# Front of the cross attention: fewer warm-up products, folded keys in row groups of 64, the turn of z and one weight conversion put elsewhere

## The chip, the cores and the metric

The program runs on the 8 cores of one Trainium2 chip. Each core works alone: core c takes sequence c // 4 of the batch and writes 128 of its 512 rows; there is no exchange between cores. A core has TensorE (matrix products and transposes, results go to PSUM, eight banks of 2 KB a partition), VectorE and ScalarE (both read PSUM), GpSimd (SBUF only) and SyncE, which here only issues loads. Each engine runs its own list of instructions in order; semaphores tie the lists together. The metric is the device time of the slowest core.

## The reference, cut to what matters

A decoder of two layers. The change touches the cross attention of the first one, and the work just ahead of it:

```python
x = x + attn0(x)                       # 16 positions back; here only its gap form is needed
xn = layernorm(x)
q = xn @ Wq                            # 128 -> 16 heads of 64
k, v = split(context @ Wkv)            # 77 context rows, 96 -> 16 heads of 64
attn = softmax(where(mask, q @ k.T * 64 ** -0.5, -inf))
x = x + (attn @ v) @ Wo + bo           # 16 heads of 64 -> 128
# then: expert FFN (gelu, 8 experts and a shared one), delta-rule attention,
# a second cross attention, expert FFN (silu)
```

The kernel folds the weights around the context: the scores of head h are xn @ (Wq_h K_h^T), and the output is attn @ (V_h Wo_h). So it builds once a matrix of 128 rows and 16 x 77 columns ("folded keys") and one of 16 x 77 rows and 128 columns ("folded values").

## The kernel before, in words

**Stage A (up to about 20 us).** VectorE normalises x (line 1031 on: z, four tiles of 128 rows) and the other sequence, while TensorE runs 28 products of a zero tile (`keep_warm(W[0], 7)`; W is a table of such counts, W[23] and W[24] stand a little later). Then it transposes z (`turn(A, z)`: four 128 x 128 transposes, line 1389; ScalarE moves the result to xT, line 517), multiplies (1406), transposes the difference to the other sequence (`turn(AD, a_zo)`), and so on to line 1425, whose result VectorE adds and normalises again (`norm_twice`, line 1060 on: the new z).

**Folding (17 to 27 us).** TensorE: keys of the context (1420, 8 products of 77 columns, two heads each: head 2p on partitions 0 to 63, head 2p + 1 on 64 to 127); Wq transposed (1433); values transposed (1442); folded keys (1449); folded values (`b_out_values`, 1462, group 0 of three here). A product of 4-byte numbers shows as two passes in the trace. ScalarE moves each result from PSUM to SBUF. For the folded keys two heads share one product: b_kT holds head 2p in the upper and head 2p + 1 in the lower half of the partitions, each in its own 77 columns, and zeros elsewhere, which GpSimd writes at the start (line 421). So one product with all 128 rows and 154 columns gives both heads.

**Loop (28 to 62 us).** 8 units (a tile of 128 rows, 8 heads), in a pipeline of 11 steps i: TensorE scores (`b_scores(i)`), VectorE maximum (1086), ScalarE exp (600, 8 of 77 columns), VectorE sum (1092), GpSimd weighting (436), TensorE transposes (`b_turn_unit`, 1498) and projection (1534, `b_project`). Beside this, the expert weights are split into a high and a low half-precision part: ScalarE makes the high part (`high_c(e)`, 523), VectorE the low part (`split_c(e)`, 1067). In which step each stands is written out by hand: `for e in range(1, 3)`, `high_c(i + 2)` and the table BESIDE. Splitting e = 4 frees the first buffer for which SyncE has a later load (410).

After the loop come the tail normalisation, the turn of F and the expert stage, where TensorE is busy without a break for some 50 us.

The semaphore b_fold counts ScalarE's evictions of folded pieces; B_FOLD says from which count each kind starts.

## Time and profile before

| | |
|---|---|
| device time, median of 3 runs | 203.61 us (203.58 to 203.91) |
| the profiled execution's own time | 204.94 us |
| its span, slowest core (core 0) | 202.7 us |
| spans of the other cores | 200.4 to 201.6 us |
| busy in the span: TensorE, VectorE, ScalarE, GpSimd | 92%, 68%, 66%, 26% |
| chain that ended last: TensorE, VectorE, ScalarE | 74%, 14%, 5% |
| line 1395 (zero products that only keep TensorE busy) | 43.0 us in 171 products |

TensorE's 92% include the 43 us of line 1395, which compute nothing; the chain says on which stretches TensorE is waited for. The profiled execution is 1.33 us longer than the median of the three timed runs, and its slowest core is 1.1 us longer than the next one, so both are to be kept in mind when a sum is made in it. A transpose or product is modelled with its own latency, so rows of TensorE overlap; the distance from start to start is what it costs.

### The profile page before, as it was taken

The page shows a single profiled execution, that of the slowest core. Times are in us where ns is not written, and L with a number is a line of the kernel's source. Part 1 is how long each engine was busy: PE and PEld are TensorE (multiplying, and loading weights), DVE is VectorE, ACT ScalarE, POOL GpSimd, SP SyncE. Part 2 cuts the span into 40 slices and gives each one's busy share as a digit, 9 for nine tenths or more (in the row PEclk, how much of TensorE's full clock was granted, in tenths as well). Part 3 has the DMA queues.
Part 4 walks back from the last instruction along what each step waited for, and adds up shares of the span by engine and source line. Part 5 has one row for each costly group of instructions (what it writes and reads, how often), then busy time and mean ns, then how long its engine had stood idle before and what let it go on. Part 6 is the DMA issues. An engine that isn't in the chain of part 4 may idle for free.

```text
span 202.7 us, 5354 instructions; the slowest of 8 cores (200.4 to 202.7 us)
## 1 busy us (share of the span) xinstructions
PE 187.2 (92%) x2173; PEld 134.1 (66%) x2173; DVE 137.7 (68%) x402; ACT 132.9 (66%) x295; POOL 53.0 (26%) x52
## 2 busy tenths in 40 slices
PE   7999999798599999999999999889999998899891
PEld 2437967587495567677777865674987545749791
DVE  1915969769746489799999988897522355146974
ACT  2035969998821599998999997667354851506460
POOL 8400002243330000000041030420699535023371
PEclk9999999999969999999999999988999999999999
DMA  4999989303120000303039410000000000000000
GB/s 116 231 330 361 235 301 305 101 0 116 31 85 3 0 0 3 118 3 115 5 124 247 158 57 0 3 5 0 3 3 6 3 3 0 0 0 5 0 5 13
DMA packets 7376, 15.69 MB, mean 77 GB/s; under 512 B 1955, under 2 KB 4235, under 8 KB 7256
## 3 DMA queue, kind: packets, MB, share of 16 engines
q1 hardware_dynamic: 7352, 15.35, 25.2%
q8 instruction: 17, 0.28, 0.6%
q14 instruction: 7, 0.06, 0.1%
HBM read 15.28 MB, written 0.07 MB: 76 GB/s over the span
## 4 chain that ended last, share of the span: by engine, by line
PE 74%; DVE 14%; ACT 5%; issue 3%; POOL 2%; POOLq 0%; DVEq 0%; ACTq 0%
PE ps L1592 12%; PE ps L1579 12%; PE ps L1395 11%; PE ps L1690 5%; PE ps L1534 4%; PE ps L1490 3%; PE ps L1389 2%; PE ps L1498 2%; PE ps L1462 2%; PE ps L1675 2%; PE ps L1919 2%; PE ps L1767 1%; PE ps L1879 1%; PE ps L1892 1%; DVE hid L1363 1%
## 5 line engine op out<-in xcount | busy, mean ns | idle before, releaser
L1395 PE MATMUL ps<-warm 128*128 128x512 f16 (+1 forms) x171 | 43.0, 396 | 1.2 <-DVE warm L1024 1.2
L1395 PEld LDWEIGHTS ps<-warm 128*128 128x128 f16 x171 | 17.1, 104 | 19.3 <-issue 4.3
L1592 PEld LDWEIGHTS ps<-cwf,arena 128*128 128x128 f16 x432 | 24.8, 98 | 1.9
L649 ACT ACTIVATE hid<-ps,fb 128x512 f32<-128x512 f32 x36 | 24.0, 689 | 2.3 <-PE ps L1579 2.2
L1592 PE MATMUL ps<-cwf,arena 128*128 128x128 f16 x432 | 25.4, 219 | 0.0
L430 POOL TENSOR_TENSOR rt<-rt,minus_half 128x1 f32<-128x1 f32 (+2 forms) x9 | 8.6, 950 | 64.1 <-DVE rt L1145 46.5
L1128 DVE SCALAR_TENSOR_TENSOR arena<-hid,arena 128x512 f16<-128x512 f32 x36 | 23.2, 686 | 2.9 <-ACT arena L654 2.9
L1579 PE MATMUL ps<-arena,cwf 128*128 128x512 f16 x108 | 24.8, 379 | 0.0
L654 ACT ACTIVATE arena<-hid 128x512 f16<-128x512 f32 x36 | 21.8, 636 | 0.0
L436 POOL TENSOR_TENSOR arena<-arena,sm 128x616 f32<-128x616 f32 x8 | 9.7, 1216 | 39.7 <-DVE sm L1093 39.7
L1579 PEld LDWEIGHTS ps<-arena,cwf 128*128 128x128 f16 x108 | 10.3, 99 | 11.2
L600 ACT ACTIVATE arena<-ps,sm 128x77 f32<-128x77 f32 x64 | 15.0, 394 | 0.5 <-DVE sm L1086 0.5
L1534 PE MATMUL ps<-arena 128*128 128x128 f32 (+1 forms) x80 | 10.7, 287 | 2.4 <-DVE arena L1082 2.4
L1117 DVE SCALAR_TENSOR_TENSOR pre<-ps,comb,pre 128x128 f32<-128x128 f32 x40 | 11.7, 344 | 1.2 <-PE ps L1592 0.8
L489 POOL TENSOR_TENSOR arena<-arena 128x1152 f16<-128x1152 f32 x5 | 11.8, 2373 | 2.2 <-ACT arena L536 2.2
L1534 PEld LDWEIGHTS ps<-arena 128*128 128x128 f32 (+1 forms) x80 | 10.2, 201 | 3.1 <-DVE arena L1082 2.8
L1919 PE MATMUL ps<-hid,arena 128*128 128x128 f16 x162 | 10.5, 219 | 0.9 <-DVE hid L1363 0.9
L1490 PE MATMUL ps<-arena,xT 128*128 128x308 f32 x32 | 10.6, 421 | 0.0
L1919 PEld LDWEIGHTS ps<-hid,arena 128*128 128x128 f16 x162 | 9.4, 98 | 1.5 <-DVE hid L1363 1.2
L529 ACT ACTIVATE arena<-arena 128x1152 f16<-128x1152 f32 x9 | 10.4, 1155 | 0.0
L1086 DVE TENSOR_REDUCE sm<-ps 128x8 f32<-128x616 f32 x8 | 6.4, 796 | 5.3 <-PE ps L1490 5.2
L503 POOL TENSOR_TENSOR hid<-hid 128x384 f16<-128x384 f32 x8 | 7.2, 913 | 8.9 <-ACT hid L810 8.9
(292 smaller groups left out, 352.1 us busy)
## 6 DMA issues: line engine op xcount, KB each, us to landing
arena<-in_fw SPq DMA_DIRECT2D x9, 576.0 KB, 3.9
arena<-in_cw SPq DMA_DIRECT2D x5, 512.0 KB, 19.6
hid<-in_cw SPq DMA_DIRECT2D x4, 512.0 KB, 10.2
wx<-in_wxkv SPq DMA_DIRECT2D x1, 768.0 KB, 7.5
tabs<-in_tabs SPq DMA_DIRECT2D x1, 764.0 KB, 18.9
wx<-in_wxq SPq DMA_DIRECT2D x1, 512.0 KB, 8.5
wx<-in_wxo SPq DMA_DIRECT2D x1, 512.0 KB, 8.8
rows<-in_rows SPq DMA_DIRECT2D x1, 452.0 KB, 16.8
```

Of the source, the lines that this page charges most:

```text
L489: nc.gpsimd.tensor_tensor(fw[:, 1, e, :], f_stage[:, e % FSLOTS, :], fw[:, 0, e, :], ALU.subtract).then_inc(s("f_split_pool"), 1)
L600: ins = nc.scalar.activation(unit(u)[:, j, :], score_ps(u)[:, j // UC, j % UC, :], ACT.Exp, bias=per_head(u, B_MAX)[:, j:j + 1])
L649: nc.scalar.activation(hid[:, g % 2, c, :], ps[:, c, :], ACT.Gelu_apprx_tanh, bias=fb1[:, g, c:c + 1], scale=1.0 / (XS * WS)).then_inc(s(" ...
L654: nc.scalar.activation(hp[:, g % 2, 0, c - 1, :], hid[:, g % 2, c - 1, :], ACT.Copy, scale=HS).then_inc(s("c_high"), 1)
L1117: ins = nc.vector.scalar_tensor_tensor(pre[:, t, :], y, by, pre[:, t, :], ALU.mult, ALU.add)
L1128: nc.vector.scalar_tensor_tensor(hp[:, g % 2, 1, c, :], hid[:, g % 2, c, :], HS, hp[:, g % 2, 0, c, :], ALU.mult, ALU.subtract).then_inc(s ...
L1395: mm(ps[:, bank, at:at + w], warm[:, 0:128], warm[:, 0:w], start=start, stop=True, skip_group_check=not start)
L1490: ins = mm(ps[:, bank, 0:UC * CTX], xT[:, 128 * t:128 * t + 128], b_z[:, o:o + UC * CTX], start=False, stop=True, skip_group_check=True)
L1534: ins = mm(ps[:, Y_BANK[t], 0:128], b_pT[0:w, k, :], b_vo[0:w, k, :], start=(k == 0), stop=(k == XK - 1))
L1579: ins = mm(ps[:, c, :], cw[:, p, g, 128 * c:128 * c + 128], xs[:, q, :], start=(i == 0), stop=(i == 2))
L1592: ins = mm(ps[:, 4 + g % 2, 128 * t:128 * t + 128], hp[:, g % 2, p, c, 128 * t:128 * t + 128], cw[:, q, g, F0 + D * c:F0 + D * c + D], sta ...
L1919: ins = mm(ps[:, 2 + 2 * (g % 2) + up, P * c:P * c + P], fw[:, p, g, o:o + P], f_xs[:, q, :], start=(i == 0 and c == 0), stop=(i == 2), sk ...
```

## The change

Five things are done at once, all between the start and the end of the loop:

1. W[0] goes from 28 to 19, and W[23], behind the first turn, from 4 to 3.
2. b_kT keeps its two heads one above the other without zeros ([8, 77] in place of [8, 2, 77]). Each head's folded key is a product of its own, with 64 rows of the array (`tile_position=(0, 0)` or `(64, 0)`) and 77 columns; the two heads of a pair write to different banks. Eight products of 154 columns become sixteen of 77, the three evictions (`b_keys`, 462, 462 and 308 columns) four of 308. GpSimd's memset of b_kT goes.
3. `turn(X, z)` stands ahead of `b_out_values(0)` in TensorE's list, and ScalarE's eviction of it ahead of that of the folded values. `b_out_values(0)` now waits for all four evictions of folded keys, as it writes bank 3. The six zero products around the turn (W[1], W[2]) go.
4. `high_c(0)` leaves the place between the evictions of Wq and of the values, and stands behind the turn and the folded values; `high_c(e)` for e from 2 to 8 comes one step later, so that one stands in step i = 7, which had none.
5. `split_c(0)` leaves the place ahead of the loop and stands in step 0; each other but 4 and 5 comes later, and one stands in step i = 4, which had none.

```diff
-B_FOLD = {"k": 0, "qT": 2, "vT": 4, "z": 6, "vo": 9}
+B_FOLD = {"k": 0, "qT": 2, "vT": 4, "z": 6, "vo": 10}
-W = (28, 2, 4, 14, 8, 22, 4, 1, 19, ...
+W = (19, 2, 4, 14, 8, 22, 4, 1, 19, ...
-        b_kT = cut(XP, 2, CTX)
+        b_kT = cut(XP, CTX)
-            nc.gpsimd.memset(b_kT, 0.0).then_inc(s("b_zero"), 1)
...
-            high_c(0)
...
             def b_keys(g):
-                n = 2 * CTX * min(3, XP - 3 * g)
-                o = 6 * CTX * g
                 act.wait_ge(s("b_fold_ps"), B_FOLD["z"] + g + 1)
-                nc.scalar.activation(b_z[:, o:o + n], ps[:, g, 0:n], ACT.Copy, scale=XD ** -0.5).then_inc(s("b_fold"), 1)
+                half, k = divmod(g, 2)
+                nc.scalar.activation(b_z.rearrange("p (c k n) -> p c k n", k=2, n=CTX)[:, 4 * half:4 * half + 4, k, :],
+                                     ps[:, half + 2 * k, 0:4 * CTX].rearrange("p (c n) -> p c n", n=CTX), ACT.Copy,
+                                     scale=XD ** -0.5).then_inc(s("b_fold"), 1)
...
-            for g in range(3):
+            for g in range(4):
                 b_keys(g)
-            b_out_values(0)
...
             turn(X, "x_g", "x_b")
-            for e in range(1, 3):
+            b_out_values(0)
+            for e in range(2):
                 high_c(e)
...
-                if 1 <= i < NE - 2:
-                    high_c(i + 2)
+                if 1 <= i < NE - 1:
+                    high_c(i + 1)
...
-            split_c(0)
-            BESIDE = {0: 1, 1: 2, 3: 3, 5: 4, 7: 5}
+            BESIDE = {0: 0, 1: 1, 3: 2, 4: 3, 5: 4, 7: 5}
...
             pe.wait_ge(s("b_fold"), B_FOLD["qT"] + 2)
-            for g in range(3):
-                for p in range(3 * g, min(3 * g + 3, XP)):
-                    o = 2 * CTX * (p - 3 * g)
-                    ins = mm(ps[:, g, o:o + 2 * CTX], b_qT[:, p, :], b_kT[:, p, :, :].rearrange("p a k -> p (a k)"),
-                             start=True, stop=True)
-                ins.then_inc(s("b_fold_ps"), 1)
+            for g in range(2):
+                for p in range(4 * g, 4 * g + 4):
+                    for k in range(2):
+                        q, o = slice(XD * k, XD * k + XD), CTX * (p - 4 * g)
+                        ins = mm(ps[:, g + 2 * k, o:o + CTX], b_qT[q, p, :], b_kT[q, p, :], start=True, stop=True,
+                                 tile_position=(XD * k, 0))
+                        if p == 4 * g + 3:
+                            ins.then_inc(s("b_fold_ps"), 1)
...
+            turn(X, z)
             need(pe, "wxo")
+            pe.wait_ge(s("b_fold"), B_FOLD["z"] + 4)
             b_out_values(0)
-            keep_warm(W[1], 6)
-            turn(X, z)
-            keep_warm(W[2], 7)
             pe.wait_ge(s("xT_ready"), X + 1)
```

**TensorE, from the second half of the transposed values to the first scores, before.** arena holds b_qT, b_kT, b_z and the values; wx holds the weights; warm is the zero tile.

```order
L1442 MATMUL ps<-ctxT,wx 128x77 [waits b_fold]
L1442 MATMUL ps<-ctxT,wx 128x77 x3
L1449 MATMUL ps<-arena 128x154 [waits b_fold]
L1449 MATMUL ps<-arena 128x154 x7
L1462 MATMUL ps<-wx,arena 128x128 [waits b_fold,in_wxo]
L1462 MATMUL ps<-wx,arena 128x128 x6
L1395 MATMUL ps<-warm 128x512 x2
L1389 MATMUL ps<-ident,z 128x128 [waits z_ready] x4
L1395 MATMUL ps<-warm 128x512 x4
L1487 MATMUL ps<-mask_b,ident_b 128x308 [waits b_fold,b_mask,xT_ready]
```

After:

```order
L1440 MATMUL ps<-ctxT,wx 128x77 [waits b_fold]
L1440 MATMUL ps<-ctxT,wx 128x77 x3
L1448 MATMUL ps<-arena 128x77 [waits b_fold]
L1448 MATMUL ps<-arena 128x77 x15
L1387 MATMUL ps<-ident,z 128x128 [waits z_ready] x4
L1462 MATMUL ps<-wx,arena 128x128 [waits b_fold,in_wxo]
L1462 MATMUL ps<-wx,arena 128x128 x6
L1486 MATMUL ps<-mask_b,ident_b 128x308 [waits b_fold,b_mask,xT_ready]
```

The eight products of 154 columns have become sixteen of 77; the four transposes stand right behind them and the folded values behind these, with nothing between them and the first scores (1486).

**ScalarE, from the eviction of transposed Wq to the first exp, before.** cwf holds the split expert weights, in_stage0 is the load of the first one.

```order
L567 ACTIVATE arena<-ps 128x512 [waits b_fold_ps] x2
L523 ACTIVATE cwf<-hid 128x1024 [waits in_stage0]
L574 ACTIVATE arena<-ps 64x4x77 [waits b_fold_ps]
L574 ACTIVATE arena<-ps 64x4x77
L574 ACTIVATE arena<-ps 64x4x77 [waits b_fold_ps]
L574 ACTIVATE arena<-ps 64x4x77
L583 ACTIVATE arena<-ps 128x462 [waits b_fold_ps] x2
L583 ACTIVATE arena<-ps 128x308 [waits b_fold_ps]
L588 ACTIVATE arena<-ps 128x512 [waits b_fold_ps]
L517 ACTIVATE xT<-ps,cols 128x512 [waits turned]
L523 ACTIVATE cwf<-hid 128x1024 [waits in_stage1]
L523 ACTIVATE cwf<-hid 128x1024 [waits in_stage2]
```

After:

```order
L566 ACTIVATE arena<-ps 128x512 [waits b_fold_ps] x2
L572 ACTIVATE arena<-ps 64x4x77 [waits b_fold_ps]
L572 ACTIVATE arena<-ps 64x4x77
L572 ACTIVATE arena<-ps 64x4x77 [waits b_fold_ps]
L572 ACTIVATE arena<-ps 64x4x77
L580 ACTIVATE arena<-ps 128x4x77 [waits b_fold_ps] x4
L516 ACTIVATE xT<-ps,cols 128x512 [waits turned]
L587 ACTIVATE arena<-ps 128x512 [waits b_fold_ps]
L522 ACTIVATE cwf<-hid 128x1024 [waits in_stage0]
L522 ACTIVATE cwf<-hid 128x1024 [waits in_stage1]
L598 ACTIVATE arena<-ps,sm 128x77 [waits b_max]
```

The conversion of in_stage0 has moved from ahead of the values' four evictions to behind the turn (516) and the folded values (587), where two conversions stand as before, of 0 and 1 in place of 1 and 2.

**VectorE, loop steps 3 (its last row) to 5, before.** sm holds maxima and sums; a TENSOR_REDUCE from ps is a maximum, one from arena a sum.

```order
L1093 RECIPROCAL sm<-sm 128x8 [waits dve_chain]
L1082 COPY arena<-ps 128x512 [waits b_turn_ps]
L1086 TENSOR_REDUCE sm<-ps 128x8 [waits b_sc]
L1092 TENSOR_REDUCE sm<-arena 128x8 [waits b_exp]
L1093 RECIPROCAL sm<-sm 128x8 [waits dve_chain]
L1086 TENSOR_REDUCE sm<-ps 128x8 [waits b_sc]
L1067 SCALAR_TENSOR_TENSOR cwf<-arena,cwf 128x1024 [waits c_whigh]
```

After:

```order
L1080 COPY arena<-ps 128x512 [waits b_turn_ps]
L1084 TENSOR_REDUCE sm<-ps 128x8 [waits b_sc]
L1066 SCALAR_TENSOR_TENSOR cwf<-hid,cwf 128x1024 [waits c_whigh]
L1090 TENSOR_REDUCE sm<-arena 128x8 [waits b_exp]
L1091 RECIPROCAL sm<-sm 128x8 [waits dve_chain]
L1084 TENSOR_REDUCE sm<-ps 128x8 [waits b_sc]
L1066 SCALAR_TENSOR_TENSOR cwf<-arena,cwf 128x1024 [waits c_whigh]
```

Between the maximum of step 4 and the sum of unit 3 a low part (1066) has come in.

## Rows read from the trace of the kernel before

**Rows 1.** The cores: span and granted TensorE clock
```profile
core 0: 202.7 us, clock 0.983
...
core 5: 201.5 us, clock 0.990
core 6: 200.4 us, clock 0.995
```

**Rows 2.** The chain of waits, core 0: start us, us, what
```profile
1.19 8.29 PE ps L1395 x28
...
10.02 0.79 ACT xT L517
...
10.94 1.10 PE ps L1406 x2
...
20.88 1.75 PE ps L1442 x16
22.63 2.15 PE ps L1449 x16
24.77 1.56 PE ps L1462 x14
...
26.77 0.44 PE ps L1389 x4
27.20 0.86 PE ps L1395 x4
...
28.07 0.31 PE ps L1487
```

**Rows 3.** TensorE, its first transposes, core 0
```profile
9.32 0.60 PE L1389 MATMUL ps<-ident,z 128*128 128x128 f32 x4
```

**Rows 4.** VectorE in order of time, core 0: start, us, line, operation
```profile
7.12 1.10 DVE L894 TENSOR_SCALAR z<-res,bn,rt 128x128 f32<-128x128 f32 x4
...
9.57 0.69 DVE L1040 TENSOR_TENSOR arena<-z,arena 128x512 f32<-128x512 f32 x1
...
23.98 1.12 DVE L894 TENSOR_SCALAR z<-pre,bn,rt 128x128 f32<-128x128 f32 x4
...
38.46 1.22 DVE L1067 SCALAR_TENSOR_TENSOR cwf<-hid,cwf 128x1024 f16<-128x1024 f32 x1
...
42.29 0.80 DVE L1092 TENSOR_REDUCE sm<-arena 128x8 f32<-128x616 f32 x1 [0.41 <-ACT arena L600]
```

**Rows 5.** Core 5, TensorE's and VectorE's first rows in order of time
```profile
9.79 0.60 PE L1389 MATMUL ps<-ident,z 128*128 128x128 f32 x4
...
6.63 1.11 DVE L894 TENSOR_SCALAR z<-res,bn,rt 128x128 f32<-128x128 f32 x4
```

**Rows 6.** Core 6, TensorE: its first transposes
```profile
10.14 0.60 PE L1389 MATMUL ps<-ident,z 128*128 128x128 f32 x4
```

**Rows 7.** ScalarE in order of time, core 0
```profile
21.45 1.06 ACT L523 ACTIVATE cwf<-hid 128x1024 f16<-128x1024 f32 x1
22.40 1.73 ACT L574 ACTIVATE arena<-ps 64x308 f32<-64x308 f32 x4
...
30.42 1.83 ACT L600 ACTIVATE arena<-ps,sm 128x77 f32<-128x77 f32 x8 [0.51 <-DVE sm L1086]
```

**Rows 8.** TensorE from 163.0 us, core 0: products with 64 rows and 128 columns
```profile
163.25 0.71 PE L1860 MATMUL ps<-wdo,wx 64*128 64x128 f32 x8
163.90 0.49 PE L1868 MATMUL ps<-rows,ident 128*128 128x128 f32 x2
```

**Rows 9.** TensorE in the attention loop, core 0
```profile
45.93 0.31 PE L1487 MATMUL ps<-mask_b,ident_b 128*128 128x308 bf16 x1 [0.39 <-ACT arena L600]
...
55.61 2.04 PE L1534 MATMUL ps<-arena 128*128 128x128 f32 x12 [2.17 <-DVE arena L1082]
```

**Rows 10.** GpSimd in the attention loop, core 0
```profile
43.40 1.21 POOL L436 TENSOR_TENSOR arena<-arena,sm 128x616 f32<-128x616 f32 x1 [1.49 <-DVE sm L1093]
```

**Rows 11.** Stretch, TensorE busy, granted clock, DMA; core 0
```profile
58.00:60.00 2.00, 2.00 (x11) 0.50 0.00 0
```

More of the change, by code:

```diff
@@ L55 @@
 XZ = XW + 2 * CTX - P
-B_FOLD = {"k": 0, "qT": 2, "vT": 4, "z": 6, "vo": 9}
+B_FOLD = {"k": 0, "qT": 2, "vT": 4, "z": 6, "vo": 10}
 KQ = HT + 1
 KB = GH * GK + GH
-W = (28, 2, 4, 14, 8, 22, 4, 1, 19, 3, 3, 12, 8, 3, 17, 3, 0, 5, 2, 0, 3, 2, 4, 4, 3)
+W = (19, 2, 4, 14, 8, 22, 4, 1, 19, 3, 3, 12, 8, 3, 17, 3, 0, 5, 2, 0, 3, 2, 4, 3, 3)
 XS, WS, HS = 2.0 ** 10, 2.0 ** 6, 2.0 ** 4
@@ L554, in _ @@
             nc.scalar.activation(a_v, ps[:, 3, :], ACT.Identity, bias=col("a_bv")).then_inc(s("a_v"), 1)
-            act.wait_ge(s("b_zero"), 2)
+            act.wait_ge(s("b_zero"), 1)
             for g in range(2):
@@ L561, in _ @@
                     ins = nc.scalar.activation(
-                        b_kT[q, 4 * g:4 * g + 4, k, :],
+                        b_kT[q, 4 * g:4 * g + 4, :],
                         ps[q, 6 + g, 0:4 * CTX].rearrange("p (c n) -> p c n", c=4), ACT.Copy)
@@ L1478, in b_scores @@
                     pe.wait_ge(s("b_mask"), 1)
-                    pe.wait_ge(s("b_fold"), B_FOLD["z"] + 3)
+                    pe.wait_ge(s("b_fold"), B_FOLD["z"] + 4)
                 if u == 1:
```

## The prediction, made before the changed kernel was run

> **What bounds the kernel now.** I read the spans of the cores first, then the chain of waits, then each engine in order of time around the places of the chain. The spans [rows 1]: 202.7 us in the slowest core, 201.5 and 200.4 in two others, so what a core loses to its own clock matters as much as a microsecond of work. The chain up to 28 us is almost all TensorE: zero products from 1.19 to 9.48 [rows 2], then transposes, products and folding without a hole. But two stretches of it wait for nothing that computes. VectorE has the four tiles of z ready at 7.12 + 1.10 = 8.22 [rows 4]; TensorE takes them up at 9.32 [rows 3], since its 28 zero products aren't done. And the second z is ready at 23.98 + 1.12 = 25.10 [rows 4], while TensorE turns it at about 26.6 (26.77 in the chain), behind the folded values and two zero products; the scores start at 28.07 [rows 2]. These two places decide, and all behind the first scores (the loop, the expert stage) then starts earlier by what they give, as its engines wait for one another and not for a load.
>
> **Part 1, the warm-up.** A zero product costs 0.86 / 4 = 0.215 us at the full clock [rows 2]. Nine fewer are 1.94 us: TensorE comes to the transposes at 9.32 - 1.94 = 7.38. Then VectorE is late: the last tile is there at 8.22, and with 0.04 for the signal (the trace's gaps of this kind are 0.02 to 0.05) the last transpose starts at 8.26. ScalarE began 10.02 - 9.32 = 0.70 after the first of four, at 0.44 / 4 = 0.11 each (the chain's turn at 26.77), so 0.37 after the last: 8.63 in place of 10.02. Gain 1.39, and the product on xT starts at 10.94 - 1.39 = 9.55. The zero product taken out behind the turn only fills this wait. Next the other transposes need VectorE's difference, ready at 9.57 + 0.69 = 10.26 [rows 4]; TensorE comes to them at 9.55 + 0.94 = 10.49, so 0.2 us is left and 1.39 holds. In core 5 TensorE started the turn at 9.79 and VectorE is ready at 6.63 + 1.11 = 7.74 [rows 5]: there the whole 1.94 is gained. Bounds: 0.9 (x lands half a microsecond later than here, TensorE waits) and 1.94.
>
> **Part 2, from the transposed values to the scores.** All minus 1.39: the folded keys start at 22.63 - 1.39 = 21.24. Their price is the one number that the trace doesn't hold. 77 columns with all rows cost 1.75 / 16 = 0.109 us a pass (line 1442) [rows 2], so 32 passes one behind the other are 3.5 us (upper bound; before: 16 passes, 2.15). The nearest row has what the change asks for, 64 rows in alternate halves: 8 passes at 163.25, the next product at 163.90 [rows 8], 0.65 in all, 0.081 a pass with entry and exit counted. The last of them ends at 163.25 + 0.71 = 163.96, and one is modelled with 0.27 like the transposes, so the eighth starts at 163.69, seven steps of 0.063 behind the first. I take this row: 32 x 0.063 = 2.0, end at 23.2. With 0.081 for all it would be 2.6.
>
> The Trainium skill (TensorE: Matmul & The Clock Gate, section LDWEIGHTS) says that a weight load costs by its columns whatever its rows, an estimate of 128 / 1.2 = 107 ns each: 32 loads would be 3.4 us. The same page (Part 3, The mechanism) lets a load overlap products of another row group only. Here the two passes of one product share a group and only the next product changes it. Rows 8 show this very pattern at half the price, so the trace speaks for the overlap; the first rule alone is the rival B.
>
> ScalarE: without `high_c(0)` (0.95 us from 21.45 to 22.40 [rows 7]) the values' four evictions run at 20.4 to 22.1. A piece of 308 columns takes 1.73 / 4 = 0.43 [rows 7]; four for the folded keys. The first half of the products is ready at about 22.3, so two pieces are done at 23.2, the other two at 24.1. The new z is ready at 25.10 - 1.39 = 23.71, its last transpose starts at 23.75, ScalarE moves it from 24.12 to 24.90. TensorE's folded values wait for the fourth eviction, 24.1, and take 1.56 [rows 2]: the scores start at 25.66 (xT has long been there). 28.07 - 25.66 = 2.41, of it 1.39 from part 1 and 1.02 from here. So the six zero products (0.43 + 0.86) were worth about what goes, and the wait that takes their place is that for the fourth eviction. Bounds for this part: 25.5 at best (evictions of 0.35), and with 3.5 us of products the chain 24.73, 25.6, 27.2: then only 0.87 of gain in all.
>
> **Part 3, conversions.** Before the first exp ScalarE has now the folded values' eviction and two conversions, 0.55 + 2 x 0.95 = 2.45 behind the first scores, where exp started 30.42 - 28.07 = 2.35 behind them [rows 7]: 0.1 late, and the next thing that it does waits for TensorE anyway. VectorE: in step 0 the part of 0 stands where that of 1 stood. In step 4 one is new, 1.13 us (the row at 38.46, less its overlap) [rows 4]; the sum there waited 0.41 for exp [rows 4], so it is 0.7 late, and with it GpSimd's weighting (43.40 [rows 10]) and the six transposes behind. Behind these TensorE waited 0.39 for another exp [rows 9]; 0.3 is left, and ahead of the next point of the chain VectorE has work of its own (maximum 5, part 4). Cost 0; without that cover 0.3. In step 7 ScalarE has one more conversion (0.95): exp of unit 7 ends about 0.95 later, of which 0.7 lies beside VectorE's other sums and copies; GpSimd ends 0.27 later. TensorE takes these transposes behind four others and a wait of 2.17 [rows 9], so 0 in a core where its clock falls there, 0.27 in one where not. GpSimd's missing memset frees nothing: it waits for VectorE afterwards. Loads: no issue on SyncE's queue moves, only their order in time; the first one that waits for a split (e = 4) keeps its step.
>
> **Sum.** Core 0: 1.39 + 1.02 = 2.4, own time 204.94 - 2.4 = 202.5. The three timed runs are at 203.61, 1.33 lower than the profiled execution, about what core 0 is above core 5 [rows 1]. A slowest core like core 5 gains 1.94 + 1.02 = 3.0 less up to 0.27. I take 2.6 from the median: 201.0 us, likeliest range 200.4 to 201.6.
>
> **The clock.** With TensorE idle for 2.17 us ahead of 55.61 [rows 9], core 0's clock stands at 0.50 (1.2 GHz) in the stretch from 58 to 60 us [rows 11]. Core 6 has no such fall. From its first transposes core 5 needs 201.5 - 9.79 = 191.7, core 6 200.4 - 10.14 = 190.3 [rows 1, 5, 6]: a fall costs 1.4. The idle stretch stays as long, and starts 2.4 to 3 us earlier; which cores it meets can change, but with eight of them one is likely met, as before.
>
> **Rivals.**
> A. As forecast, 66%: 201.0.
> B. The row groups don't overlap (32 passes at 0.109): gain 0.87 in core 0, 1.4 in one like core 5. For it speaks that a product's two passes share their group, against it rows 8. 202.5. 12%.
> C. TensorE's clock falls once more in the slowest core, in front (the transposes now wait one by one between 7.4 and 8.3, and zero products are gone at three places) or at both places of the loop's end: 201.0 + 1.4 = 202.4. For it: less fill; against: no wait there is longer than 0.9, and the fall that the trace shows came behind 2.17. 12%.
> D. Slower: each change of row group empties the array. Rows 8 leave 0.65 - 8 x 0.055 = 0.2 for one entry and exit, if passes overlap fully (half of 0.109); if each of the sixteen products paid it, folding takes 16 x (0.22 + 0.2) = 6.7 us, ends at 27.9, and the scores start at 30.4: 2.3 later than now, 206.0. It turns from gain to loss above 4.4 us for the 32 passes (0.136 each). Against it: rows 8 have four products in alternate halves and pay once. The Trainium skill (TensorEngine Tiling, Key Properties) says that a change of the tiling mode drains the array, one of the tile alone doesn't; by that rule too it is paid once, not sixteen times. 4%.
> E. No core is met by the fall at the loop's end, or all gain 3.0: 199.7. 6%.
>
> **Numbers.** The range holding 8 in 10 reaches from 200.1 (into E) to 202.6 (B and C in). From 0.2% (0.4 us, what a measurement of this kernel can tell) on it counts as a difference: faster are A, E, nearly all of B and C, 0.93; within 0.2% 0.03; slower 0.04.
>
> **What would show it.** In the changed trace of core 0: the first transposes from about 7.4 with waits for VectorE, ScalarE at 8.6 (right if x lands as here). The folded keys in about 2.0 us (2.6 is still A, 3.5 is B, above 4.4 D), four evictions ending about 0.9 behind them, folded values waiting for ScalarE and not for TensorE, first scores at 25.7, first exp 2.5 behind. From there to the end each core's distance as before, but for its clock. The forecast is wrong if the first scores lie behind 26.7, or if the loop from the first scores to the first transposes of F is over 0.5 us longer at the same clock.

## The result, and the profile after

The changed kernel takes 202.0 us (median of six runs, 200.97 to 202.79) where the kernel before, beside it, takes 203.88 (203.58 to 204.29): 0.9884 of it, 95% interval 0.9851 to 0.9917. Timed a second time, on another chip with the last group of experiments, it took 201.89 us against 205.13, 0.9842 (0.9811 to 0.9873). So 1.2 to 1.6% less; 2.4 and 3.2 us by the ratios. The forecast was 201.0 us and 200.1 to 202.6. (The ratios leave out executions over 1.5% above the kernel's fastest, or with half of the chip slowed: six of twelve each in runs 2 and 5 below, whose medians are of all, and two of run 9's seven, among them its profiled one.)

The profiled execution's own time is 202.79 us (before: 204.94). Its cores, to be held against [rows 1]:

```profile
core 0: 197.3 us, clock 0.995
core 1: 200.2 us, clock 0.976
...
core 6: 197.3 us, clock 0.994
core 7: 200.6 us, clock 0.976
```

Core 0 is 5.4 us shorter than in [rows 1] and core 6 3.1, but the slowest core, now core 7, only 2.1 shorter than the slowest before. The spread between the cores has grown from 2.3 to 3.3 us, and what spreads them is the clock.

**The front, core 0.** TensorE in order of time (start us, us, line, out<-in, count, and in brackets the idle time before and what ended it):

```profile
1.19 5.82 PE L1393 MATMUL ps<-warm 128*128 128x512 f16 x19 [1.19 <-DVE warm L1023]
7.23 1.00 PE L1387 MATMUL ps<-ident,z 128*128 128x128 f32 x4 [0.23 <-DVE z L893]
8.07 0.81 PE L1393 MATMUL ps<-warm 128*128 128x512 f16 x3
9.32 1.12 PE L1404 MATMUL ps<-xT,wa 128*128 128x512 f32 x2 [0.44 <-DMA wa<-in_wa]
...
20.97 2.01 PE L1448 MATMUL ps<-arena 64*128 64x77 f32 x32
22.91 0.98 PE L1387 MATMUL ps<-ident,z 128*128 128x128 f32 x4
23.86 1.80 PE L1462 MATMUL ps<-wx,arena 128*128 128x128 f32 x14
25.49 0.30 PE L1486 MATMUL ps<-mask_b,ident_b 128*128 128x308 bf16 x1
```

Counts here and below are of passes, two for each product of 4-byte numbers. The transposes now wait for VectorE and take 1.00 us where they took 0.60 [rows 3]. The folded keys' 32 passes take 2.01 us, the new transposes stand ahead of the folded values, and the first scores start at 25.49 where they started at 28.07 [rows 2]. ScalarE in the same stretch:

```profile
22.11 1.64 ACT L580 ACTIVATE arena<-ps 128x308 f32<-128x308 f32 x4 [0.18 <-PE ps L1448]
23.92 0.78 ACT L516 ACTIVATE xT<-ps,cols 128x512 f32<-128x512 f32 x1 [0.17 <-PE ps L1387]
25.69 0.60 ACT L587 ACTIVATE arena<-ps 128x512 f32<-128x512 f32 x1 [0.99 <-PE ps L1462]
26.18 1.99 ACT L522 ACTIVATE cwf<-hid 128x1024 f16<-128x1024 f32 x2
28.08 1.82 ACT L598 ACTIVATE arena<-ps,sm 128x77 f32<-128x77 f32 x8
```

The four evictions are done at 22.11 + 1.64 = 23.75. The folded values still wait for the last of them. Their first weight load (PEld is TensorE's engine for loads), here and then in core 0 of run 3 below, whose last eviction ends at 23.33:

```profile
23.82 1.64 PEld L1462 LDWEIGHTS ps<-wx,arena 128*128 128x128 f32 x14
...
23.40 1.64 PEld L1460 LDWEIGHTS ps<-wx,arena 128*128 128x128 f32 x14
```

Both stand 0.07 us behind the end of the last eviction, and so they do in all eight cores of either kernel. In the changed kernel this load comes 0.13 us behind the end of the last transpose's own, in run 3 0.01 to 0.03. The first exp stands 2.59 behind the first scores (before: 2.35).

**All cores.** One core says little where each has its own clock, so here are the medians over the eight cores of a profiled execution. "Loop" is the time from the first scores to the first transposes of F behind it, read in each core (us).

```
                                  before    after
first transposes of z              9.69      7.64
first scores                      28.44     25.63
loop, cores whose clock holds     36.24     36.61 to 36.67
loop, cores whose clock falls     37.46     37.45 to 37.77
from there to the end            135.45    135.32
```

The front gives 2.8 us, the loop takes 0.4 back where the clock holds (in two cores before, in three after) and 0 to 0.3 where it falls, and the median behind it doesn't change.

### The profile page after: what moved, and what is told of

The parts are those of the page before. It is cut to its first block, busy times and chain, and to the rows that moved or that the text cites. A ratio compares the mean times of both kernels' runs of the same rounds, so it can differ in the third digit from the quotient of the medians.

```text
span 200.6 us, 5354 instructions; the slowest of 8 cores (197.3 to 200.6 us)
## 1 busy us (share of the span) xinstructions
PE 184.8 (92%) x2173; PEld 132.5 (66%) x2173; DVE 137.7 (69%) x402; ACT 133.4 (67%) x296; POOL 52.0 (26%) x51
## 4 chain that ended last, share of the span: by engine, by line
PE 74%; DVE 14%; ACT 5%; issue 3%; POOL 2%; POOLq 0%; DVEq 0%; ACTq 0%
PE ps L1591 12%; PE ps L1578 12%; PE ps L1393 10%; PE ps L1689 5%; PE ps L1533 4%; PE ps L1489 3%; PE ps L1387 2%; PE ps L1497 2%; PE ps L1462 2%; PE ps L1674 2%; PE ps L1918 2%; PE ps L1766 1%; PE ps L1891 1%; PE ps L1878 1%; DVE hid L1361 1%
## 5 line engine op out<-in xcount | busy, mean ns | idle before, releaser
L1393 PE MATMUL ps<-warm 128*128 128x512 f16 (+1 forms) x155 | 40.0, 404 | 1.2 <-DVE warm L1023 1.2
L1393 PEld LDWEIGHTS ps<-warm 128*128 128x128 f16 x155 | 15.8, 106 | 18.4 <-issue 5.4
```

Of the source, the lines that this page charges most:

```text
L1393: mm(ps[:, bank, at:at + w], warm[:, 0:128], warm[:, 0:w], start=start, stop=True, skip_group_check=not start)
```

## What the loop takes back

TensorE, ScalarE and VectorE of the changed kernel at the loop's end, core 0, whose clock holds there:

```profile
53.02 1.60 PE L1533 MATMUL ps<-arena 128*128 128x128 f32 x12 [2.17 <-DVE arena L1080]
55.70 0.88 PE L1497 MATMUL ps<-ident,arena 128*128 128x128 f32 x6 [0.64 <-POOL arena L435]
...
50.17 1.11 ACT L522 ACTIVATE cwf<-arena 128x1024 f16<-128x1024 f32 x1
...
51.38 1.90 ACT L598 ACTIVATE arena<-ps,sm 128x77 f32<-128x77 f32 x8
...
53.31 0.80 DVE L1090 TENSOR_REDUCE sm<-arena 128x8 f32<-128x616 f32 x1 [0.35 <-ACT arena L598]
```

and the same two TensorE rows before, core 6:

```profile
56.43 1.60 PE L1534 MATMUL ps<-arena 128*128 128x128 f32 x12 [2.17 <-DVE arena L1082]
58.66 0.94 PE L1498 MATMUL ps<-ident,arena 128*128 128x128 f32 x6 [0.18 <-POOL arena L436]
```

The ninth conversion (50.17) pushes the last exp back; VectorE's sum waits 0.35 us for it, GpSimd's weighting is late with the sum, and TensorE's last six transposes wait 0.64 where they waited 0.18.

## The experiments

The time is that of the slowest core, and which one that is changes from execution to execution. So the table has, beside the ratio, the median span of a core (all eight cores of the timed executions) and the median of the slowest ones. Both are of the executions that the ratios take. The median core of the kernel before is at 201.0 or 201.1 us on each of the three chips of the runs.

```
kernel                         ratio (95%)            median core   slowest core (median)
before                         1                      201.0-201.1   202.4-203.2
after, first time              0.9884 (.9851-.9917)   198.55        199.85
after, second time             0.9842 (.9811-.9873)   198.65        199.75
1 warm-up only                 0.9918 (.9886-.9951)   199.55        200.7
2 warm-up put back             1.0019 (.9982-1.0055)  200.2         202.7
3 whole rows                   0.9895 (.9860-.9930)   198.45        200.45
4 conversions put back         0.9885 (.9857-.9913)   199.0         200.2
5 ten tiny products            1.0000 (.9959-1.0040)  199.6         202.75
6 last conversion later        0.9836 (.9802-.9870)   198.65        199.9
7 gap filled                   0.9830 (.9792-.9867)   198.1         200.1
8 warm-up back, fewer          0.9911 (.9881-.9941)   199.7         201.5
9 gap filled, conv. later      0.9768 (.9741-.9795)   197.5         198.1
10 both gaps                   0.9785 (.9760-.9809)   197.6         198.4
11 gap filled, whole rows      0.9805 (.9774-.9837)   197.25        198.55
```

Runs 1 to 4 shared a chip (before 204.72 us), 5 to 8 another (205.46), 9 to 11 and the second time of the changed kernel a third (205.13). The changed kernel's own two ratios lie 0.4% apart, so ratios from different chips compare only so far.

**1. The warm-up alone**: the kernel before with nine zero products fewer ahead of z, and one fewer behind the turn.

```diff
-W = (28, 2, 4, ..., 4, 4, 3)
+W = (19, 2, 4, ..., 4, 3, 3)
```

> The kernel before with the two warm-up counts of the changed one (28 to 19, 4 to 3) and nothing else. My theory (the front is one chain, TensorE's start sets it): the first transposes run when VectorE's z is ready, 1.4 us earlier in a core whose clock rises early, 1.9 in one where it rises late; the first scores follow as before, at about 26.7 us; in all 203.9 - 1.7 = 202.2, ratio 0.992. Rival (the fall of TensorE's clock decides): the front is earlier, but the slowest core loses it again at half clock, so the ratio is 0.997 or above though the scores start at 26.7.

Measured 202.96 us, 0.9918. First transposes at 7.65, first scores at 26.50 (medians of the cores), loop 36.25 in seven cores, as before where the clock holds: 1.9 us earlier at the scores, 1.5 in the median core. The expectation of 0.992 was met. That is part 1 by itself; the other parts then have 0.9 to 1.0 us in the median core.

**2. The warm-up put back**: the changed kernel with the 28 and the 4.

```diff
-W = (19, 2, 4, ..., 4, 3, 3)
+W = (28, 2, 4, ..., 4, 4, 3)
```

> The changed kernel with the warm-up counts of before (28 and 4). My theory: the second part stands by itself, the first scores start at about 27.0 us in a core like core 0 of before (28.07 less 1.0), 203.9 - 1.0 + 0.1 to 0.3 in the loop = 203.1, ratio 0.996. With e1 it sums up to what the whole change gives. Rival: the two are not additive, since the later z hides the folding: then e2 alone gives nothing (ratio 1.000) or all (0.990).

Measured 206.78 us (before: 204.72), 1.0019 in the comparison, where 0.996 was expected: no gain is left, though its first scores (27.50) are 0.9 us earlier than before and no core's clock falls in the loop (36.6 in all eight). Six of the eight cores lose time in one place, 100 us later. TensorE of core 5, its stretch from 130 to 132 us (the third number from the end is the granted clock), and the one instruction packet of that stretch (queue: packets, MB, share of 16 engines over 126.5 to 126.6 us):

```profile
126.42 1.24 PE L1644 MATMUL ps<-wx 32*32 32x32 f32 x122 [0.26 <-ACT wx L686]
129.01 0.32 PE L1644 MATMUL ps<-wx 32*32 32x32 f32 x6 [1.35 <-issue]
129.53 3.62 PE L1651 MATMUL ps<-wd,xT 128*128 128x256 f32 x8
...
130.00:132.00 2.00, 2.00 (x6) 1.64 (x5) 1.83 (x7) 1.30 (x4) 1.16 (x2) 0.50 0.00 0
...
q8 instruction: 1, 0.02, 56.2%
```

Six passes before the end of 128 small ones that take 10 ns each, TensorE stands still for 1.35 us (0.87 to 0.94 in the other five) and waits for nothing that the profile shows. Behind it the clock is at 0.50, 1.2 GHz: the eight passes that follow take 3.62 us (3.26 to 3.62 in the six cores) in place of 2.05.

**3. Whole rows**: the changed kernel with the folded keys as before (one product of 154 columns a pair, three evictions), all else changed.

```diff
-                    for k in range(2):
-                        q, o = slice(XD * k, XD * k + XD), CTX * (p - 4 * g)
-                        ins = mm(ps[:, g + 2 * k, o:o + CTX], b_qT[q, p, :], b_kT[q, p, :], ..., tile_position=(XD * k, 0))
+                    o = 2 * CTX * (p - 3 * g)
+                    ins = mm(ps[:, g, o:o + 2 * CTX], b_qT[:, p, :], b_kT[:, p, :, :].rearrange("p a k -> p (a k)"), ...)
```

> The changed kernel, but the folded keys as before: eight products of 154 columns over all rows with zeros, three evictions, GpSimd's memset back; the turn stays ahead, the warm-up short. My theory: the folding took 2.15 us against 2.0, and three evictions end as early as four (first scores at 25.7 or 25.8), so the time is that of the changed kernel within 0.2 us: the row groups are not what gains. Rival: they are; without them the scores start 0.4 us or more later and the ratio is 0.2% or more above the changed kernel's (0.988).

Measured 202.71 us, 0.9895. Core 0:

```profile
20.56 2.31 PE L1447 MATMUL ps<-arena 128*128 128x154 f32 x16
22.70 0.87 PE L1387 MATMUL ps<-ident,z 128*128 128x128 f32 x4
23.43 1.80 PE L1460 MATMUL ps<-wx,arena 128*128 128x128 f32 x14
25.07 0.30 PE L1484 MATMUL ps<-mask_b,ident_b 128*128 128x308 bf16 x1
```

From the folded keys' start to the first scores it is 4.51 us here and 4.52 with row groups (25.49 - 20.97). The 0.2 us that the row groups save are spent again at once: half by transposes that wait for z a tile at a time (0.98 in place of 0.87), half by the folded values' wait for the fourth eviction. The row groups gain nothing here; what gained in part 2 was the turn put ahead of the folded values with the six zero products gone, two edits that no run takes apart, and the conversion moved out of the front (run 4). Run 11 says it once more.

**4. The conversions put back** to their places before the change.

```diff
+            high_c(0)
...
-                if 1 <= i < NE - 1:
-                    high_c(i + 1)
+                if 1 <= i < NE - 2:
+                    high_c(i + 2)
...
-            BESIDE = {0: 0, 1: 1, 3: 2, 4: 3, 5: 4, 7: 5}
+            split_c(0)
+            BESIDE = {0: 1, 1: 2, 3: 3, 5: 4, 7: 5}
```

> The changed kernel with all weight conversions where before had them (e = 0 ahead of the values' evictions, e + 2 in the loop, the low parts as before). My theory: ScalarE is 0.95 us later with the values' evictions and 0.5 us later with the fourth eviction of folded keys, so the first scores start 0.5 us later than in the changed kernel (26.0 to 26.3), and the loop is 0.1 to 0.4 shorter: 0.1 to 0.4 us slower than the changed kernel in all. Rival 1: the move is worth its full 0.95. Rival 2: the extra conversion in step 7 costs as much as the move gives, and this one is as fast or faster.

Measured 202.27 us, 0.9885. The scores start 0.2 to 0.5 us later (26.09), as expected: the folded values wait for a later fourth eviction, and the loop is 36.24 again where the clock holds: there part 3 takes back in the loop what it gives in front. Where the clock falls the loop is as long with either placing (37.45 to 37.9), and the front's gain stays; so the median core is 0.35 to 0.55 us longer (199.0) than the changed kernel's and run 3's. The time doesn't show it: its ratio is that of run 3 within the intervals.

**5. Ten tiny products**: to tell a fixed place in TensorE's instruction list from the warm-up itself, the changed kernel with ten zero products of 8 columns added near 64 us, as many as run 2 has more.

```diff
             keep_warm(W[4], 6)
+            keep_warm(10, 6, 8)
```

> The changed kernel with ten zero products of 8 columns added behind those ahead of the expert stage (under 0.6 us of work, in a stretch where TensorE fills time). The question is why e2 lost what its earlier scores had gained: its trace has TensorE waiting 0.9 to 1.35 us for nothing that the profile shows in the middle of the 128 small products at 128.6 us, six before their end, and the clock falling behind that in six cores. The kernel before has such a wait ten products later, of 0.2 to 0.4; e2 has ten products more ahead of it. Theory: the wait belongs to a fixed place in TensorE's list of instructions (the next block of instructions isn't there yet), so ten more products move it into the run of small ones here too: wait of 0.9 or more at that place, clock falls behind it, time 2 to 4 us above the changed kernel (ratio about 1.000). Rival: the wait in e2 came from its clock or the moment in time; then this kernel is within 0.5 us of the changed one (0.988 to 0.991).

Measured 206.75 us, 1.0000. The front is untouched (first scores 25.84), and the wait of run 2 is back at the very same product, here in core 0:

```profile
128.48 0.26 PE L1645 MATMUL ps<-wx 32*32 32x32 f32 x6 [0.89 <-issue]
128.67 0.33 PE L1649 MATMUL ps<-ident,arena 128*128 128x128 f32 x1
128.84 2.94 PE L1652 MATMUL ps<-wd,xT 128*128 128x256 f32 x8
```

In this profile it is one core of eight, but in the executions of the ratio 35% of the cores have a mean clock below 0.984 (8 and 10% in the changed kernel's two timings), and the slowest is at 202.75 us in place of 199.9. So ten of the cheapest instructions cost all that the change gives. The place goes by count. Counted in the traces, it is the same in every kernel: wherever a core has a wait of 0.15 us or more without a releaser between 120 and 136 us, it stands behind TensorE's pass number 1098, in 47 cores of the profiled executions. In the changed kernel that is behind the third of the eight long ones (`wd,xT` in the rows); ten instructions more put it 3 + 1 (a transpose) + 6 = 10 places earlier, six before the small ones' end. Ten fewer (run 1, against the kernel before, whose wait is at three of eight too, as the change takes 16 zero products of one pass away and adds 16 passes) put it behind the fifth of the 32 that follow, 5 + 5 = 10 later, and sixteen fewer (run 3) behind the eleventh. Run 1, core 1, and run 3, core 6:

```profile
129.65 0.34 PE L1661 MATMUL ps<-wx 32*32 32x32 f32 x27 [0.20 <-issue]
```

```profile
129.61 0.32 PE L1658 MATMUL ps<-wx 32*32 32x32 f32 x21 [0.15 <-issue]
```

**6. The last conversion later**: the ninth weight converted behind the last exp.

```diff
-                if 1 <= i < NE - 1:
+                if 1 <= i < NE - 2:
                     high_c(i + 1)
+                if i == UNITS:
+                    high_c(NE - 1)
```

> The changed kernel with the ninth conversion (e = 8) behind the last exp in place of ahead of it. In cores without a fall of the clock the loop lasts 33.15 us from the first scores to the zero products at its end, against 32.78 before and in e1 and e4. Theory: this conversion ahead of exp 7 makes the 0.37; here the loop is 32.8 again where the clock stays, and 34.0 or so where it falls; 0.0 to 0.3 us faster than the changed kernel, hardly to be told in the total. Rival: the low part put into step 4 makes it; then 33.15 stays.

Measured 202.0 us, 0.9836. Core 0:

```profile
53.09 1.60 PE L1535 MATMUL ps<-arena 128*128 128x128 f32 x12 [2.17 <-DVE arena L1082]
55.33 0.93 PE L1499 MATMUL ps<-ident,arena 128*128 128x128 f32 x6 [0.19 <-POOL arena L435]
```

The 0.64 is 0.19 again, the loop 36.24 in six cores and 37.47 in the two whose clock falls. This conversion alone makes the loop's 0.37 us. The median core (198.65) doesn't show it. In the timed executions 27 of 40 cores have a mean clock below 0.992; that falls in the loop hide the gain there is likely, but not shown.

**7. The gap filled**: two zero products with four-byte operands in the wait of 2.17 us at the loop's end (three more of them stand for eleven short ones behind the loop, so that TensorE's count of passes changes by one only).

```diff
+            def keep_long(n, bank):
+                for _ in range(n):
+                    mm(ps[:, bank, 0:512], warm32[:, 0:128], warm32.unsqueeze(1).to_broadcast([P, 2, 256]),
+                       start=True, stop=True)
...
+                    if k == 4 and t == 2:
+                        pe.wait_ge(s("b_exp"), UNITS - 1)
+                        keep_long(2, 0)
                     if k == 4:
                         pe.wait_ge(s("b_pT_dve"), t + 1)
```

> The changed kernel with TensorE's idle stretch at the loop's end (2.2 us, behind the first eight passes of the third projection) filled by two zero products of 4-byte numbers on bank 0 (four passes, 1.8 us), and one TensorE instruction fewer in the zero products at the loop's end, so that the list is as long as before within one. Theory: the fall of the clock there (five of eight cores in the changed kernel, 33.15 against 34.0 to 34.3 us of loop) goes in all cores, the slowest core gains 0.9 to 1.1: 201.0 to 201.3, ratio 0.984. Rival 1: the clock falls somewhere else instead (about 130 us), ratio 0.988 as now. Rival 2: the passes delay the projection and cost as much as the clock gives.

Measured 202.21 us, 0.9830. No core's clock falls in the loop, 36.6 us in all eight; the median core gains 0.5. In the ten profiled executions without this filling 35 of 80 cores fall in the loop, though none of run 2's and one each of run 1's and run 8's. The slowest core does not gain (200.1): in the profiled execution cores 5 and 7 fall later, between 132 and 136 us.

**8. The warm-up back, with fewer instructions elsewhere**: run 2 with eleven of TensorE's instructions fewer (`warm32` products for short ones at three places).

```diff
-            keep_warm(W[3], 5)
-            keep_warm(W[4], 6)
+            keep_warm(3, 5)
+            keep_long(3, 5)
...
+            keep_long(2, 6)
...
-                    keep_warm(W[22], 6)
+                    keep_long(1, 6)
```

> The kernel e2 (the change with the warm-up counts of before) with eleven TensorE instructions fewer, by zero products of 4-byte numbers (two passes of twice the length) in place of zero products of 2-byte ones at the loop's start, its end and ahead of the expert stage; the filled time is the same within 0.3 us. Theory of the fixed place: the wait in the small products goes (it falls behind them, 0.2 to 0.4 long), and the turn and the folded keys show their own worth: first scores at 27.2 to 27.9 as in e2, total 203.9 - 1.0 + 0.37 (loop) = 203.3, ratio 0.996 to 0.997. Rival: e2's loss is that of the late front; then it stays at 1.000 or above.

Measured 203.59 us, 0.9911: the wait has moved out of the small products (0.16 to 0.39 us, behind the fourth of the eight long ones, in seven cores), and run 2's kernel then gains 0.9%. That is the price of the place: 1.1% between two kernels with the same front, on two chips. It gains more than the 0.3 to 0.4% expected. The expectation took the loop 0.37 us longer; but seven of its eight cores hold their clock there, at 36.6 us, where six of eight had 37.46 before.

**9. Gap filled and last conversion later**, both edits together.

> The changed kernel with two long zero products in the loop's last wait (as in the run that filled the gap) and the ninth expert weight converted behind the last exp instead of before it. Theory (a fall at the loop's end costs 0.9 to 1.2 us, and the ninth conversion ahead of exp 7 costs 0.37 us in a core without a fall): no core falls in the loop and the loop takes 32.8 us in place of 33.15 in all cores; cores that don't fall later end near 197.3. The time is set by a core with the second fall, 199.5 to 200 us, so 201.6 to 202.0 us and 0.980 to 0.984 of before. Rival (what the loop loses is given back in a wait behind it, so that only falls count): the loop is 32.8 but every core ends where it did with the gap filled alone, 197.3 to 198.1 without the second fall.

Measured 200.23 us, 0.9768: 0.8% below the changed kernel on the same chip, the lowest of all, and below the 0.980 to 0.984 expected. The intervals don't touch. Its loop is 36.24 in every core, and the median core is 0.6 below run 7's, on another chip; so the loop's gain isn't given back behind it, as the rival had it. In five of its seven executions no core's mean clock is below 0.993 and the slowest core is at 198.1 (median). In the profiled one, 203.78 us, the second fall is there all the same: the clock of core 4 stands at 0.50 from 128 to 136 us, that of core 7 from 132 to 134. Its loop's end, core 3, whose clock holds:

```profile
52.83 1.60 PE L1546 MATMUL ps<-arena 128*128 128x128 f32 x12 [0.45 <-DVE arena L1082]
55.06 0.93 PE L1507 MATMUL ps<-ident,arena 128*128 128x128 f32 x6 [0.19 <-POOL arena L435]
```

**10. Both gaps**: run 9 with two zero products more ahead of the 20 products on `spread`.

```diff
+            keep_warm(2, 6)
             pe.wait_ge(s("d_vsilu"), 1)
```

> As the run before it, with two zero products of 512 columns more (0.43 us) between the transposition of the shared keys and the 20 products on `spread`, where TensorE waits 0.32 to 0.62 us for ScalarE. Theory (the second fall is brought on by the idle time ahead of these products, about 0.6 us there and 0.3 of an instruction wait a microsecond earlier): the granted clock stays at 1.00 from 130 to 142 us in all cores, no core is over 198.5 us, and the time is 199.8 to 200.8 us, 0.973 to 0.978 of before; it would then be faster than both kernels by over 1 us. Rival (the fall comes whatever stands in this gap, by the chip's other load): cores still fall between 130 and 142 us and lose 1.7 us there, the slowest is at 199.5 to 200.2, the time within 0.2% of the run before it. A third way: the zero products delay the 20 products by 0.1 us where the wait was 0.32, so cores without a fall end up to 0.1 later.

Measured 200.56 us, 0.9785. Core 3, and the clock of the stretch behind:

```profile
128.74 0.60 PE L1395 MATMUL ps<-warm 128*128 128x512 f16 x2
129.46 2.87 PE L1689 MATMUL ps<-e_kv,spread 77*128 77x144 f32 x20
...
134.00:142.00 8.00, 8.00 (x173) 6.32 (x171) 6.10 (x18) 4.52 (x17) 3.50 (x4) 1.00 0.01 2
```

From 126 to 140 us the clock holds in all cores of the profiled execution, as the theory wanted, but in most executions it held in run 9 too, and the time is not below run 9's. The run doesn't tell the theory from its rival; what sets off the second fall stays open.

**11. Run 9 with whole rows.**

> As the run with the gap filled and the last conversion later, but with the folded keys in one product of 154 columns a pair as before the change (all 128 rows, half of them zeros, three evictions). Theory (the row groups' products are shorter, 2.0 us in place of 2.15, but their four evictions end as late as the three, so the row groups give nothing): scores within 0.3 us of the run with them, the time within 0.2% of it. Rival (the row groups carry part of the gain): 0.3 to 0.6 us slower. It also has 16 of TensorE's instructions fewer ahead of the expert stage, so the wait without a releaser should stand behind the eleventh of the 32 small products that follow the long ones, 0.1 to 0.25 us long, in place of behind the third or fourth of the eight long ones.

Measured 200.75 us, 0.9805; the median core is at 197.25, 0.25 below run 9, the slowest 0.45 above it. No effect of the row groups either way that these runs can tell. No wait of 0.15 us or more without a releaser is left between 124 and 134 us in any core; I had expected one at the 32 small products. One of 0.14 us stands behind pass 1098 in core 3.

**12. The changed kernel again**, for a ratio on the same chip.

> The changed kernel once more, beside the three below, so that their ratios share a chip. Expected 0.984 to 0.989 of the kernel before. TensorE's clock falls behind the loop's end in most cores (scores to the loop's last zero products 34.0 to 34.3 us there, 33.15 in the others) and a second time around 132 to 138 us in one or more cores, which are then the slowest, at 200 us or above, while cores without the second fall end at 197.3 to 199.3. If the second fall isn't there in this profile and the slowest core is still above 200, the spread of the cores has another cause.

Measured 201.89 us, 0.9842. Its profiled execution has 201.5 us in core 2, which is a case of its own. TensorE, and the clock from 12 to 14 us:

```profile
10.85 1.59 PE L1404 MATMUL ps<-xT,wa 128*128 128x512 f32 x2 [1.63 <-DMA wa<-in_wa]
12.23 1.06 PE L1387 MATMUL ps<-ident,arena 128*128 128x128 f32 x4
...
12.00:14.00 2.00, 2.00 (x8) 1.10 (x6) 0.00 (x0) 0.67 (x2) 0.00 (x0) 0.50 1.07 217
```

TensorE came so early that it waited 1.63 us for the load of `wa`, its clock fell in front, and its first scores stood at 28.31, where the same core had 28.43 before the change. One core of sixteen in the two profiled executions; core 5 of run 1 waits 1.27 us for the same load, and its first scores stand at 27.85.

## Why the prediction was right, and where it wasn't

The time lies within the range, and by the ratio the size was right: 201.0 of 203.61 is 0.987, between the two measured 0.988 and 0.984. The microseconds missed by 1.0, within the range: the time is that of the slowest core, and what that one gains isn't what a core gains. Step by step:

- **Part 1.** VectorE's z as the new bound: right. The size was low in core 0: the tiles were ready 0.37 us earlier here (VectorE's z started at 6.75, not at the 7.12 of [rows 4]). ScalarE takes the turned z at 8.34 (forecast 8.63), and the product on xT starts at 9.32 (forecast 9.55): 1.62 gained and not 1.39. What I had no row for is the load of `wa`. Of the 0.44 us that TensorE waits, 0.38 are there in cores whose load has landed too, as a wait for ScalarE; so it costs 0.06 here, 0.3 in core 5, and in core 2 of run 12, with the fall of the clock behind it, all but 0.1 us of what the change gives up to the first scores. That fall in front is rival C's, seen in one core of sixteen. Over the cores the first transposes gained 2.05, the upper bound being 1.94.
- **Part 2.** The folded keys in 2.0 us: 2.01. First scores at 25.66 in core 0: 25.49. The wait is the one forecast, for the fourth eviction: forecast till 24.1, and the folded values start at 23.86 behind an eviction that ends at 23.75. The 0.35 us between 24.1 and 23.75 are the front's 0.27 (the keys start at 20.97, not 21.24) and evictions of 1.64 us where 1.72 were forecast. It is short, as the last transpose waits for z till nearly then. What the forecast didn't see is that so the row groups decide nothing (run 3). Of the price itself: 32 passes in 2.01 are 0.063 us a pass where whole rows cost 0.109 [rows 2]. The Trainium skill (TensorE: Matmul & The Clock Gate, section LDWEIGHTS) has a weight load's time set by its columns and not its rows, an estimate of 128 / 1.2 = 107 ns each. The whole rows' 0.109 agrees with that. Where row groups alternate the trace shows passes 63 ns apart, each with its load, so there the loads overlap. Rival B falls, and D with it.
- **Part 3.** The mechanism was right, exp 7 late behind one conversion more; the term was mis-sized: "0 in a core where its clock falls there, 0.27 in one where not" is 0 to 0.3 and 0.37 to 0.43. VectorE's sum is 0.35 us late, where I had 0.27, the transposes wait 0.46 more (0.64 against 0.18), and run 6 takes the whole of it away.
- **The clock.** "A fall costs 1.4": 37.46 - 36.24 = 1.22 in the loop. The other 0.2 us between cores 5 and 6 lie behind the loop. I had read one fall where the slowest core has two. TensorE before, core 0, and, where the clock holds, core 2:

```profile
133.00 3.46 PE L1675 MATMUL ps<-e_kv,spread 77*128 77x144 f32 x20 [0.62 <-ACT arena L704]
...
141.58 1.62 PE L1690 MATMUL ps<-arena,cwf 64*64 64x96 f32 x34
...
133.46 2.87 PE L1675 MATMUL ps<-e_kv,spread 77*128 77x144 f32 x20 [0.62 <-ACT arena L704]
...
140.36 1.87 PE L1690 MATMUL ps<-arena,cwf 64*64 64x96 f32 x40
```

Those are 8.58 us against 6.90: a second fall of 1.7 us, which core 0 had before and cores 1 and 7 after. Core 7 of the changed kernel:

```profile
128.50 1.24 PE L1651 MATMUL ps<-wd,xT 128*128 128x256 f32 x5 [0.27 <-issue]
...
130.85 3.33 PE L1674 MATMUL ps<-e_kv,spread 77*128 77x144 f32 x20 [0.62 <-ACT arena L703]
133.98 5.53 PE L1393 MATMUL ps<-warm 128*128 128x512 f16 x19
139.44 1.87 PE L1689 MATMUL ps<-arena,cwf 64*64 64x96 f32 x40
...
134.00:136.00 2.00, 2.00 (x6) 0.74 (x5) 1.90 (x7) 2.00 (x9) 0.00 (x0) 0.50 0.00 0
```

- **Sum.** "I take 2.6 from the median" is the step that failed in the first timing (1.9 by the medians, 2.4 by the ratio) and not in the second (3.2). A core gains 2.4 to 2.5 us, the front's 2.8 less the loop's 0.4, and that is nearly the 2.6. But the time is that of the slowest core, in the profiles of before and of the first timing one with two falls, and how far it lies above the median core isn't constant: 1.1 to 1.3 us after the change, 1.4 to 2.1 before. From the first scores to the end, at the same clock, a core takes what it took, but for the loop's 0.4; that was forecast as 0.27 at most.
- **The number of instructions** wasn't in the forecast at all. The change keeps TensorE's count ahead of the small products the same (16 products gone, 16 passes added), and so the wait stood where it had stood. With whole rows it would have moved to a cheap place, with the warm-up kept to a dear one, where the same edit brings nothing (run 2). The forecast's size is right with that coincidence, which is luck.

What is shown: the front's share (run 1, run 3), the conversion's price (runs 4, 6), that no clock falls in the loop when its gap is filled (runs 7, 9, 10, 11: none of 32 cores, against 35 of 80 without), the place by count (runs 1, 2, 3, 5, 8). What is argued: that the wait without a releaser is the supply of instructions. For it speaks that a packet of the instruction queue starts at 126.5 us in run 2's core 5, within 0.1 us of the small products' start, and that the place goes by count; but the packet takes 0.9 us (56.2% of 16 engines over 0.1 us) and TensorE goes on only 1.6 us behind its end. What is open: what sets off the second fall. The length of the wait without a releaser alone doesn't: core 2 of the changed kernel waits 0.39 us there and its clock holds, core 7 waits 0.27 and it falls. Nor do the runs say why hardly a core falls in the loop of runs 1, 2 and 8, whose gap isn't filled.

## What to carry to other kernels

Price a change of the front in the median core and read the slowest core by itself, counting its clock's falls one by one in time; what one core gains is not what the time gains. When zero products are taken out, look at what the engine then waits for (here a load), and at the one long wait behind which the clock falls (two zero products there and one conversion moved gave another 0.8% on top of this change). And where an engine runs through a dense stretch of very short instructions, adding or removing any instructions ahead of it can move a hidden wait into that stretch: compare the waits without a releaser before you judge the edit.

## What the runs showed of the hardware that was not expected

- A wait on TensorE at a fixed place of its instruction list, about 100 us and more behind the edit that moved it. It is 0.15 to 0.21 us among 32 small products behind the long ones, 0.15 to 0.69 among the eight long ones, and 0.87 to 1.35 just before the end of 128 passes of 10 ns each. In all of these cases it is behind pass 1098. In the last place the clock was at 0.50 behind it in the cores shown, and the kernel 1.1% longer (runs 2 and 8).
- A core's clock at 0.50 (1.2 of 2.4 GHz) costs 1.22 us at the loop's end and 1.7 us from 134 us on; it is not the same cores in every execution. Where the 2.17 us wait ahead of it was filled (0.45 left in run 9), no core fell in the loop, 32 cores in four profiled executions; without the filling 35 of 80 did.
